# A recommendation tower on one core: interaction of every tile in high and low parts, projection in three fp32r passes, and another order at the end

**Trace summary.** One profiled execution on the slowest core, in us unless ns is written; L12 is line 12 of the kernel. 1 busy time (PEld: TensorE's weight loads), 2 busy tenths in 40 slices (PEclk: granted clock), 3 DMA queues, 4 the chain that ended last, 5 costly groups with the idle time before them and its releaser, 6 DMA issues.

```text
span 171.0 us, 4766 instructions
## 1 busy us (share of the span) xinstructions
PE 140.1 (82%) x1882; PEld 100.3 (59%) x1882; DVE 108.5 (63%) x418; ACT 80.3 (47%) x192; POOL 103.5 (61%) x114
## 2 busy tenths in 40 slices
PE   1494889498928398996999799699796999968895
PEld 1371446365425396564979474587775565567783
DVE  3898252876734857786768765857667758973400
ACT  3004265553486637245564634374537544732233
POOL 5787777777777777777777777777777700000000
PEclk9999699999999879999999999999999999999999
DMA  5601651281111111111111111111111100000000
GB/s 177 243 12 30 154 225 30 46 309 35 30 30 23 34 24 30 29 27 30 27 24 31 27 34 24 29 33 23 34 27 24 31 12 0 4 4 0 0 6 0
DMA packets 4952, 8.15 MB, mean 48 GB/s; under 512 B 2105, under 2 KB 2617, under 8 KB 4802
## 3 DMA queue, kind: packets, MB, share of 16 engines
q0 software_dynamic: 3328, 3.41, 10.4%
q1 hardware_dynamic: 1298, 3.99, 6.5%
q10 hardware_dynamic: 304, 0.45, 1.0%
HBM read 7.84 MB, written 0.00 MB: 46 GB/s over the span
## 4 chain that ended last, share of the span: by engine, by line
POOL 55%; PE 20%; issue 18%; DMA 3%; DVE 2%; ACT 1%; POOLq 1%; DVEq 0%
POOL e L283 55%; PE p_o L400 3%; PE p_u L350 2%; PE p_gr L386 2%; PE p_y L438 2%; PE p_o L449 2%; DMA rows_in<-in_rows_in 2%; DMA e<-in_table,index 1%; PE p_tr L414 1%; PE p_u L477 1%; PE p_y L372 1%; POOLq L66 1%; PE p_eg L335 1%; PE p_tr L418 1%; PE p_u L325 1%
## 5 line engine op out<-in xcount | busy, mean ns | idle before, releaser
L283 POOL DMA_INDIRECT e<-in_table,index x104 | 101.3, 974 | 32.7 <-issue 31.4
L755 DVE TENSOR_REDUCE ss<-sq 128x16 f32<-128x512 f32 x32 | 21.5, 680 | 13.5 <-ACT sq L910 12.7
L737 DVE SCALAR_TENSOR_TENSOR prod<-e,p_eg 128x64 f32<-128x64 f32 x104 | 16.0, 217 | 18.6 <-PE p_eg L335 18.4
L299 PE MATMUL p_tr<-setup,e 128*128 128x128 f32 x52 | 9.5, 300 | 17.3 <-DMA e<-in_table,index 17.2
L350 PE MATMUL p_u<-wt,e 128*128 128x192 f32 (+4 forms) x128 | 21.8, 316 | 0.0
L350 PEld LDWEIGHTS p_u<-wt,e 128*128 128x128 f32 x128 | 20.4, 202 | 1.6 <-DVE e L749 1.1
L299 PEld LDWEIGHTS p_tr<-setup,e 128*128 128x128 f32 x52 | 6.0, 147 | 24.4 <-DMA e<-in_table,index 19.2
L765 DVE TENSOR_TENSOR items<-p_y,rs 128x512 f32<-128x512 f32 x30 | 19.3, 686 | 1.3
L910 ACT ACTIVATE sq<-p_y 128x512 f32<-128x512 f32 x30 | 16.1, 589 | 3.8 <-PE p_y L372 3.8
L386 PEld LDWEIGHTS p_gr<-items 128*32 128x32 f32 x1024 | 11.3, 109 | 9.2 <-issue 7.8
L372 PE MATMUL p_y<-u,wgt 64*128 64x512 f32 x60 | 15.3, 589 | 0.0
(11 more groups left out here) (164 smaller groups left out, 210.9 us busy)
## 6 DMA issues: line engine op xcount, KB each, us to landing
e<-in_table,index POOLq DMA_INDIRECT x104, 2.4
wl<-in_wl SPq DMA_DIRECT2D x1, 1280.0 KB, 5.9
w<-in_w SPq DMA_DIRECT2D x1, 768.0 KB
dense_wd<-in_dense_wd SPq DMA_DIRECT2D x1, 641.0 KB, 6.2
w_w<-in_w_w SPq DMA_DIRECT2D x1, 513.0 KB
w_dense<-in_w_dense SPq DMA_DIRECT2D x1, 512.0 KB, 6.5
wsi_touch<-in_wsi_touch ACTq DMA_DIRECT2D x1, 247.0 KB, 4.5
setup<-in_setup ACTq DMA_DIRECT2D x1, 160.5 KB, 2.7
```

The lines of the kernel that those rows point to most:

```text
L283: pool.indirect_dma_start(e[:, t, :], None, a["table"], bass.IndirectOffsetOnAxis(ap=index[:, t:t + 1], axis=0),).then_inc(first_rows if t ...
L299: last = pe.transpose(p_tr[:, i * P:(i + 1) * P], e[:, lo + 2 * i:lo + 2 * i + 2, :].rearrange("p h d -> p (h d)"), ident[:, :])
L737: last = dve.scalar_tensor_tensor(prod[:, t * DIM:(t + 1) * DIM], e[:, at + t, :], 1.0 / EMB, p_eg[:, t * DIM:(t + 1) * DIM], ALU.mult, AL ...
L755: dve.tensor_reduce(ss2[:, h, :], sq[:, h, :].rearrange("p (b j) -> p b j", j=PROJ), AX_X, ALU.add).then_inc(ss2_done, 1)
```

**Starting point.**

- time, median of 3 runs: 173.83 us (171.91 to 174.12)
- profiled execution, its own time: 172.9 us
- its span: 171.0 us, 4766 instructions
- TensorE matmul busy: 140.1 us (82%)
- TensorE weight load busy: 100.3 us (59%)
- VectorE busy: 108.5 us (63%)
- ScalarE busy: 80.3 us (47%)
- GpSimd busy: 103.5 us (61%)
- mean granted TensorE clock: 0.98 of full speed

**Reference program.**

```python
x = layer_norm(dense_t @ Wd.T, gd, bd)                                  # 512 x 128
y = layer_norm(jnp.einsum('bnd,ed->bne', sparse_t, Ws), gs, bs)         # 26 rows a sample
y = jnp.einsum('bne,pn->bep', y, Wsi)                                   # 32 items
y = layer_norm(y, gsi, bsi)
T = jnp.concatenate([x[:, None, :], jnp.swapaxes(y, 1, 2)], axis=1)
Z = jnp.einsum('bnd,bmd->bnm', T, T)
out = layer_norm(Z[:, TRIL_I, TRIL_J] @ Wl.T, gl, bl) * mask            # 512 wide, 384 kept
h = jnp.concatenate([out, r_dense_t], axis=1)
h = jnp.maximum(h @ W_top1 + b_top1, 0.0)
h = jnp.maximum(h @ W_top2 + b_top2, 0.0)
y = h @ W_top3
```

**Patch.**

- `interact` of every tile takes `z_h` with `we_h` and `we_l` (fp32r), and `interact_low` adds `z_l` with `we_h`; before, only the last tile did, and the others took one fp32 product. ScalarE makes `z_h` (`high_main`), VectorE its last block (`high_x`) and `z_l` (`split_z`).
- `project` of all rounds but the last is `wgt_h` with `u_h`, `wgt_l` with `u_h` and `wgt_h` with `u_l`; VectorE makes `u_l` from the bank (`split_u`). `fields` waits for `u_split` in place of `u_copied`.
- The result of the first two tiles stands ahead of the last three rounds, and its copy too. The pieces of the third tile's interaction stand elsewhere, its `turn_z` ahead of the last `project`.
- The last `merge` is in two pieces, three quarters of the groups ahead of `add_dense` and one quarter behind it. The order of VectorE and ScalarE in the last rounds differs.

```diff
+EARLY, LATE = (0, GROUPS // 2 - CG), (GROUPS // 2 - CG, GROUPS // 2)
...
-        first_y, middle_y, last_y = p_u[0], p_o, p_tr
+        first_y, middle_y, last_y = p_eg, p_o, p_tr
...
             def fields(q):
                 k, c = divmod(q, CHUNKS)
                 pe.wait_ge(e_scaled, q + 1)
-                wait(pe, u_copied, q - 1)
+                wait(pe, u_split, q - 1)
...
                 pe.wait_ge(u_copied, q + 1)
-                for h in range(2):
-                    r = slice(HALF * h, HALF * h + HALF)
-                    pe.matmul(y_bank(q, h), wgt[r, :], u[r, q % 2, :], start=False, stop=True,
-                              skip_group_check=True).then_inc(y_done, 1)
+                if q == ROUNDS - 1:
...
+                    return
+                for weight, part in ((wgt_h, u_h), (wgt_l, u_h), (wgt_h, u_l)):
+                    if part is u_l:
+                        pe.wait_ge(u_split, q + 1)
+                    for h in range(2):
+                        r = slice(HALF * h, HALF * h + HALF)
+                        last = pe.matmul(y_bank(q, h), weight[r, :], part[r, q % 2, :], start=False,
+                                         stop=part is u_l, skip_group_check=True)
+                        if part is u_l:
+                            last.then_inc(y_done, 1)
...
                 for j in js:
                     if j == JX:
-                        pe.wait_ge(x_moved, k + 1)
-                    last = pe.matmul(bank[:, :], z_q[:, k % 2, j, :, :].rearrange("p b g -> p (b g)"), we[:, j, :], start=(j == 0),
-                                     stop=(j == KX - 1))
-                if js[-1] == KX - 1:
-                    last.then_inc(fin_done, 1)
...
+                        pe.wait_ge(z_high, k + 1)
+                    for weight in (we_h, we_l):
+                        pe.matmul(bank[:, :], z_h[:, j, :, :].rearrange("p b g -> p (b g)"), weight[:, j, :],
+                                  start=(j == 0 and weight is we_h), stop=False, skip_group_check=True)
+
+            def interact_low(k, bank=p_o):
+
+                pe.wait_ge(z_split, 2 * k + 2)
                 for j in range(KX):
...
+                    last = pe.matmul(bank[:, :], z_l[:, j, :, :].rearrange("p b g -> p (b g)"), we_h[:, j, :],
+                                     start=False, stop=(j == KX - 1), skip_group_check=True)
                 last.then_inc(fin_done, 1)
...
                     if c == 1:
                         interact(k - 1, range(2, KX))
+                        interact_low(k - 1)
...
             q, k = ROUNDS - 1, LAST
+            pe.wait_ge(h2_ready, k - 1)
+            pe.wait_ge(prod_done, q - 1)
+            result(first_y, slice(0, (k - 1) * P))
             transposes(q - 1)
             fields(q - 2)
+            pe.wait_ge(y_ready, 1)
             e_gram(q - 1)
-            interact(k - 1, range(0, 1))
+            interact(k - 1, range(0, 2))
             project(q - 2)
             sample_gram(q - 3)
-            interact(k - 1, range(1, 2))
+            interact(k - 1, range(2, 4))
             fields(q - 1)
-            interact(k - 1, range(2, 3))
+            interact(k - 1, range(4, KX))
             transposes(q)
-            interact(k - 1, range(3, 4))
+            interact_low(k - 1)
             e_gram(q)
             project(q - 1)
-            interact(k - 1, range(4, KX))
+            sample_gram(q - 2)
             fields(q)
-            sample_gram(q - 2)
+            pe.wait_ge(u_split, q)
+            turn_z(k - 1, (p_u[0],) * (KEPT // P))
             project(q)
-            turn_z(k - 1, (p_u[1],) * (KEPT // P))
-            pe.wait_ge(h2_ready, k - 1)
-            pe.wait_ge(u_copied, ROUNDS - 1)
-            result(first_y, slice(0, (k - 1) * P))
             sample_gram(q - 1)
             hidden1_by_parts(k - 1)
             sample_gram(q)
...
-            last_interact(k)
+            interact(k, range(KX), last_o)
+            interact_low(k, last_o)
...
+            def split_u(q):
+
+                dve.wait_ge(u_copied, q + 1)
+                dve.tensor_tensor(u_l[:, q % 2, :], p_u[q % 2][:, :], u_h[:, q % 2, :].bitcast(F32),
+                                  ALU.subtract).then_inc(u_split, 1)
...
             for q in range(ROUNDS - 3):
                 k, c = divmod(q, CHUNKS)
+                split_u(q)
                 rows_sum(q + 1)
...
+                if k >= 1 and c == 0:
+                    high_x(k - 1)
...
                 if k >= 1 and c == 1:
+                    split_z(k - 1, z_q[:, (k - 1) % 2, 0:JX, :, :])
                     out_stats(k - 1)
...
             q, k = ROUNDS - 1, LAST
+            split_u(q - 2)
             rows_sum(q - 1)
             rows_scale(q - 1)
+            split_z(k - 1, z_q[:, (k - 1) % 2, 0:JX, :, :])
             norm_sum(q - 2, 0)
             norm_sum(q - 2, 1)
             norm_scale(q - 2)
+            split_u(q - 1)
+            out_stats(k - 1)
             rows_sum(q)
             rows_scale(q)
-            out_stats(k - 1)
+            out_scale(k - 1)
             norm_sum(q - 1, 0)
             norm_sum(q - 1, 1)
-            out_scale(k - 1)
             norm_scale(q - 1)
             norm_sum(q, 0)
             norm_sum(q, 1)
             norm_scale(q)
+            merge(k, EARLY)
             add_dense(k - 1)
-            merge(k)
+            merge(k, LATE)
             place_late(k)
...
+            def high_main(k):
+
+                act.wait_ge(z_moved, k + 1)
+                act.activation(z_h[:, 0:JX, :, :], z_q[:, k % 2, 0:JX, :, :], ACT.Copy).then_inc(z_early, 1)
...
                 if k >= 1 and c == 0:
                     place_main(k - 1, p_o, ALL_GROUPS)
+                    high_main(k - 1)
                     place_x_rows(k - 1, p_gr, MOVE_X, ALL_GROUPS, 1)
...
             q, k = ROUNDS - 1, LAST
+            copy_y(first_y, 0, k - 1, 1)
             copy_et(q - 1)
...
             copy_et(q)
+            out_root(k - 1)
             row_root(q)
...
             place_x(q - 1)
+            copy_gram(q - 2)
             copy_u(q)
-            out_root(k - 1)
+            gain_z_by_parts(k - 1, p_u[0], range(0, 1))
             norm_roots(q - 1)
-            copy_gram(q - 2)
+            gain_z_by_parts(k - 1, p_u[0], range(1, KEPT // P))
             place_x(q)
             squares(q, 0)
             squares(q, 1)
-            gain_z_by_parts(k - 1, p_u[1])
             norm_roots(q)
             copy_gram(q - 1)
-            copy_y(first_y, 0, k - 1, 1)
             copy_gram(q)
```

More of the change, by code:

```diff
@@ L85, in build @@
         wgt = sb("wgt", [P, EMB])
+        wgt_h = sb("wgt_h", [P, EMB], F32R)
+        wgt_l = sb("wgt_l", [P, EMB], F32R)
         wsi_touch = sb("wsi_touch", [P, PAIRS, PROJ + TOUCH])
@@ L142, in build @@
         rs = sb("rs", [P, 2 * MOST])
-        u = sb("u", [P, 2, BANK])
+        u_h = sb("u_h", [P, 2, BANK], F32R)
+        u_l = sb("u_l", [P, 2, BANK], F32R)
+        u_last = sb("u_last", [P, BANK])
         sq = sb("sq", [P, 2, BANK])
@@ L193, in build @@
                              "sd_done", "rs_done", "e_scaled"))
-        u_done, u_copied, y_done, sq_done, ss2_done, sd2_done, rs2_done, y_normed = (
-            sem(n) for n in ("u_done", "u_copied", "y_done", "sq_done", "ss2_done",
+        u_done, u_copied, u_split, y_done, sq_done, ss2_done, sd2_done, rs2_done, y_normed = (
+            sem(n) for n in ("u_done", "u_copied", "u_split", "y_done", "sq_done", "ss2_done",
                              "sd2_done", "rs2_done", "y_normed"))
@@ L304, in move_x @@
             def move_x(k, bank, at, span):
-                pe.wait_ge(merged, k + 1)
+                pe.wait_ge(merged, k + (2 if k == LAST else 1))
                 if k < LAST:
@@ L348, in fields @@
                         if bk > c:
-                            wait(pe, u_copied, q)
+                            wait(pe, u_split, q)
                         last = pe.matmul(
@@ L369, in project @@
                 pe.wait_ge(u_copied, q + 1)
-                for h in range(2):
-                    r = slice(HALF * h, HALF * h + HALF)
-                    pe.matmul(y_bank(q, h), wgt[r, :], u[r, q % 2, :], start=False, stop=True,
-                              skip_group_check=True).then_inc(y_done, 1)
+                if q == ROUNDS - 1:
+                    for h in range(2):
+                        r = slice(HALF * h, HALF * h + HALF)
+                        pe.matmul(y_bank(q, h), wgt[r, :], u_last[r, :], start=False, stop=True,
+                                  skip_group_check=True).then_inc(y_done, 1)
+                    return
+                for weight, part in ((wgt_h, u_h), (wgt_l, u_h), (wgt_h, u_l)):
+                    if part is u_l:
+                        pe.wait_ge(u_split, q + 1)
+                    for h in range(2):
+                        r = slice(HALF * h, HALF * h + HALF)
```

(51 more changed lines are left out.)

**Forecast.** The prediction took GpSimd's gathers to set the pace until about 139 us, then a TensorE, ScalarE and VectorE chain. Tail savings of 0.3 and 0.5 us against 0.4 us lost, put at 0.4 to 0.8 us, gave 173.1 us (171.0 to 175.2).

**After the run.** New time over old: 1.0472, so slower.

| | before | after |
|---|---|---|
| time, median of 6 runs each | 173.72 us | 181.8 us (179.41 to 182.06) |
| ratio, 95% interval | | 1.0472 (1.0413 to 1.0531) |
| span of the profiled execution | 171.0 us | 180.1 us |
| mean granted TensorE clock | 0.98 | 0.943 |
| from the transposes of round 15 to the end of the span | 31.8 us | 31.8 us |

The change made the kernel 4.7% slower. Ratios leave out executions that ran over 1.5% above the fastest of their kernel, such as the one of 178.65 us in the first experiment, whose trace was kept. The last row of the table is worked out from the trace: the transposes of round 15 start at 139.22 us before and at 148.26 us after, and the span ends 31.8 us later in both. So the tail, counted from there, neither won nor lost; all 9 us were lost ahead of it.

A forecast was written before the change was run, and what follows sets the result against it.

The forecast's parts named there:

- All this lies mostly under the gathers: Rounds until about 139 us: GpSimd's gathers set the pace, so the added projection and VectorE work is mostly hidden.
- a round has 0.6 us to give: Slack per round: TensorE waits 4.4 us for gathered rows in seven rounds, about 0.6 us a round.
- The projection would cost TensorE 0.43 us more a round: Projection in each round: three fp32r passes at 1.29 us replace two fp32 passes at 0.86 us, 0.43 us more.
- The strongest way to the other side: Each round: third projection pass waits for VectorE's split, TensorE loses 0.3 us in 14 rounds, 178 us; slower by over 2%: 0.13.
- The tail would win 0.4 to 0.8 us: Behind the last gather: gains and losses, less late rounds' extra passes hidden in waits, save about 0.4 to 0.8 us.
- The merge on the path: Last merge in the tail: 0.74 us over all groups shrinks to a quarter of them, 0.5 us saved.
- the low passes of the interaction: Tail, between the last transposes and their gram: five passes at 0.25 us replace one 0.86 us piece, 0.4 us lost.
- The sum: Whole kernel: about 0.4 to 0.8 us saved, giving 173.1 us.
- The three terms of the tail: Tail: 0.3 us won by the earlier first result, 0.5 us by the shorter merge, 0.4 us lost to low passes.
- the earlier result of the first two tiles: Tail: the first result leaves a place where TensorE waited behind it anyway, so only 0.3 us comes back.

The follow-up runs named there:

- the first experiment: The changed kernel with the low half of z (split_z) moved ahead of the row sums in the second round of tiles 1 and 2: 176.26 us, 1.0083 of before.

**Why the prediction was wrong.**

The forecast was 173.1 us, no change beyond 2%; measured were 181.8 us against 173.72, a ratio of 1.0472 (1.0413 to 1.0531).

**The main cause.** Since the change, the interaction of tiles 0 and 1 ends with passes over a low half of z that VectorE makes, and VectorE comes to it only behind the norm of the same round. TensorE stood there 3.2 and 3.4 us, with the next round's transposes behind it in its program. Three runs show it. With the low half of z made ahead of the row sums, and nothing else moved, the kernel took 176.26 us (1.008 of before, 0.9999 to 1.0168), so that one move gave back most of the 4.7%. With the interaction of these two tiles made as one fp32 product again, and all else changed, it took 173.26 us (0.995, 0.989 to 1.001). With the projection put back instead, it took 180.66 us (1.036, 1.0284 to 1.043), and the waits stood.

**The clock took part of it.** In stretches of 4 and 6 us around the end of these two waits and behind it the granted clock was 0.75 and 0.72; before the change it was 1.00 there. Filling the waits with four products that nobody reads brought the clock in these stretches to 1.00 and the time to 179.64 us (1.032), a gain of 2.6 us by the ratios. The traces place some 1.5 us of it in the two rounds behind the waits; the loss that remained came with TensorE held at the same two places as long as before.

The steps of the prediction, one by one:

- *"All this lies mostly under the gathers, and a round has 0.6 us to give."* This is the step that failed. It weighed the added work of each engine against an average slack for each round. The loss was no work: TensorE's busy time rose by 2.3 us only. It was an order: two stops of over 3 us on an engine that takes its instructions in program order, far above 0.6 us. The slack was over-read too: it was 4.4 us of waits for gathered rows spread over seven rounds, and these are waits of the weight load, while the matmul side waited 3.4 us in three times, not in every round, and behind the stops a round regained only 0.3 to 0.5 us (7.0 us late at round 7 and 6.0 at round 10; 10.8 at round 11 and 9.0 at round 15). The forecast read which engine does what, but not which position in VectorE's program the new producer has and what the instruction ahead of it waits for; both stand in the diff.
- *The projection would cost TensorE 0.43 us more a round.* Wrong in sign: three fp32r passes over both halves took 0.70 us at the full clock, against 0.86 for the fp32 product. The price had been taken from the bias passes, 0.43 us a pair in the chain, but the part of a chain that an instruction ends is not its rate; the fp32r passes follow each other by 0.23 us a pair. The Trainium skill, "FP8 and Floating Point Precision", section "TensorE Precision Notes", has true fp32 as four passes through the array. If an fp32r pass is taken as one of these four, an estimate by that section is three quarters of an fp32 product; the trace has 0.70 against 0.86 us, 0.81.
- *The strongest way to the other side: a third pass that waits for the split of u, 0.3 us lost in each of 14 rounds, 178 us.* A slower kernel was priced near, at 178 us, but by the wrong mechanism. With the projection put back most of the loss stayed (1.036), and with it left in parts and only the interaction of the first two tiles put back there was none (0.995).
- *The tail would win 0.4 to 0.8 us.* It won nothing: from the transposes of round 15 to the end both spans have 31.8 us. The merge on the path fell from 0.74 to 0.31 us, near the 0.5 us that was to be saved. What took it back was not the low passes of the interaction, priced at 0.4 us of TensorE: the gram behind them started 1.49 us after those transposes, 1.25 us before, and was over at about 150.6 us, ahead of VectorE, which came to its result at 151.34 us. VectorE stood on the path, with the split of u (0.59 us) and the statistics of the third tile's result in front; TensorE then waited 1.17 us for the scaled rows of round 15, where it had waited for none, and the pair products of round 14 came 9.5 us behind those transposes, 9.1 before. In the two kernels with the fp32 projection, which have no split of u, the same tail takes 31.4 us, where the other four kernels that were traced with the parts have 31.8 to 31.9: some 0.4 us of it hang on the projection's parts, which the forecast counted as hidden.
- *The sum.* The three terms of the tail (0.3 and 0.5 us won, 0.4 us lost) add up to 0.4 us, which is 173.4 us; no row stands behind the upper end of 0.8 us, nor behind 173.1. That the earlier result of the first two tiles would win 0.3 us no run isolates: in its new place it takes 1.03 us of TensorE ahead of the transposes of round 14, and the next gram waits 0.77 us for its copy.

**What stays open.** With the low half of z early the kernel was still 0.8% behind (1.0083, 0.9999 to 1.0168, with the projection in parts; 1.0084, 1.0035 to 1.0133, with the fp32 projection). With the low half of z early, taking away the 1.67 us wait for the weights' low parts as well gave nothing (1.0148, 1.0088 to 1.0208); the wait went to the next product of VectorE, the tile's normed result, 5.0 us in two times against 2.7 before. That this wait makes the rest is likely by that trace, whose rounds grew where it stands, but no run took it away.

**What to carry to other kernels.**

Where a change gives one engine a new producer for another, look up the instruction that stands ahead of the producer in its engine's program and what that one waits for; the time of the new work says nothing of this. Two VectorE instructions of 0.9 us together, placed behind a norm that needs a whole round, cost more than all the passes saved; the same instructions placed where their inputs were ready gave most of it back, 1.047 to 1.008. And a wait on TensorE was paid twice where the clock fell behind it: the work that followed ran in part at the lower level.

**What the runs showed of the hardware.**

Adding four fp32 products of 128x512 to each of two waits made the kernel faster, 181.8 to 179.64 us: the granted clock in the stretches behind stayed at 1.00 in place of 0.75 and 0.72. A shorter stop, of 1.67 us for the weights' low parts, was followed by a clock of 0.72 over 70 to 76 us in the changed kernel and by 1.00 in the same window with the projection put back, so a stop of that size did not bring the clock down each time. The Trainium skill, "TensorE: Matmul & The Clock Gate", section "HAM oscillation — how this bites in real kernels", tells of a kernel in which waits between bursts of matmuls let the clock fall and make the next burst start slow. The trace agrees with that section, with stops of 3.17 and 3.41 us ahead of the low stretches.

An fp32r pass of 128x512 followed the one ahead of it by 0.23 us at the full clock and by 0.43 us at the low one, and a pair of 64-row passes on the two halves took as long as one pass over all rows. The Trainium skill, "TensorE: Matmul & The Clock Gate", section "Wait — 56ns, not 53.3ns?", gives 426.7 ns and 215.7 ns from start to start for 512 columns at the two clocks. The trace agrees at the low one and has some 0.02 us more at the full one.
